# Query and key stacks in two waves, an earlier image load, reordered routing and softmax, and half of the first norm on ScalarE

## The chip, the cores and the metric

The kernel runs on one core of a Trainium2 chip, as one launch. The metric is device time in microseconds of that core, the median of the runs.

## What is computed

One hybrid block on 16 images of 192 channels and 32 x 32 places, all in float32:

```python
# 1. convolutional attention, per image
xn = (x - mean) * rsqrt(var + 1e-5) * ln_g + ln_b       # over the whole image
Q, K, V = (dwconv3x3(grouped_1x1(xn, wp) + bp, wd) + bd for each of q, k, v)   # 8 heads of 24 channels
attn = softmax(K^T Q / alpha)                            # 24 x 24 per head, over channels
x = w_f (V attn) + b_f + xn
# 2. token attention, causal, 6 heads of 32; t is [16, 1024, 192]
t = tokens(x); n = layernorm(t)
o = softmax(mask(q k^T / sqrt(32))) v
t = t + (o W_proj^T + b_proj) W_proj^T + b_proj          # the projection is applied twice
# 3. mixture of 4 experts, top 2 by gate softmax, on layernorm(t)
t = t + sum_e gate_e * (gelu(n w1[e] + b1[e]) w2[e] + b2[e])
out = from_tokens(t)
```

## The kernel before

Two stages follow each other. The first loops over the 16 images; for each it does the convolutional attention, the token attention and the routing of the image's tokens to experts. The second runs over 67 blocks of 512 routed rows, each through the two matrices of one expert, and combines the results. The change touches the first stage alone.

Each engine has its own list of instructions, written out by hand in the order of the code of its block (`block.sync`, `block.gpsimd`, `block.vector`, `block.scalar`, `block.tensor`); semaphores, named after what is finished, are all that orders one engine against another. An engine that waits holds up everything behind it in its list. There is no scheduler.

An image of 1024 tokens is cut into 8 chunks of 128 tokens (`NC`), a *half* is four chunks or 512 tokens (`TPC`, `BANK`). Products that need more precision than one pass gives are made of a high part (ScalarE's rounded copy) and a low part (VectorE's difference). For one image the first stage runs:

- *Channel stage.* Six rounds of convolutions (`conv`, L1513), transposes to tokens, the channel products (`channel_products`, L1546) and their softmax (`channel_logits` L908, `channel_attention` L916), the mixing weights (`mixing`) and, per chunk, the new token rows `t_sb` (`input_and_first_heads` L1573, `last_heads` L1585, added up by `channel_mixed` L961). Beside it VectorE does the routing of the image before (`route`, L1155: gating, second norm, ranks, block numbers, slots), TensorE counts its rows (`counts`, L1712), and GpSimd scatters its 1024 normed rows twice into the expert blocks, in 16 indirect transfers of 128 rows (`send`, L710; line L719).
- *First norm.* VectorE takes the statistics of each chunk (`token_stats`, L925), GpSimd raises the four variances of a half to the power -1/2 (`token_rstd`, L691), VectorE writes the normed rows `xhat` (`normed`, L937, two instructions a chunk), TensorE transposes them (`norm_transposes`, L1589), ScalarE and VectorE make the high and low parts T0, T1, T2 of the transposed rows (`high_channels`, `low_channels`).
- *Queries and keys.* Six products of 128 rows by 512 tokens (`queries_keys`, L1599, in the order `QK_ORDER`), each two heads of queries and of keys for one half: the high part `QKh` by ScalarE (L1434), the low part `QKl` by VectorE (`low_qk`, L955), then the values (`values_of_tokens`, L1613).
- *Stacks.* The scores are one product over 96 rows, high, low and high of the queries (`QS`) against high, high and low of the keys (`KS`). SyncE copies these stacks within SBUF in 24 transfers (`load_queries` L530, `load_keys` L537): first the twelve of heads 0 and 1, after the third low part, then, after the sixth, the twelve of heads 2 to 5, each over all 1024 tokens. In its list come then the next image's load (`load_image`, into memory that the convolutions read, L312), the clearing of its expert blocks (`clear_blocks`), and the 36 windowed loads for its convolutions (`load_windows`).
- *Softmax.* 48 units of one chunk of queries and one head (`SOFT`): scores by TensorE (`query_scores`, L1636), maximum by VectorE (`score_max`, L967), exponential by ScalarE (`exponentials`, L1381), transposes, copies into `PT`, which lies where `QKh` and `QKl` were, and products with the values. Unit n uses as many keys as its chunk may see. Within it VectorE norms the next image, and its first two convolutions run at the end.

Of the kernel before, what the change touches and what calls it, by code (L numbers as in the profile page):

```python
# [5 lines left out]
F32 = mybir.dt.float32  # L6
# [9 lines left out]
P = 128  # L16
# [3 lines left out]
def hybrid_block_kernel(nc, x, ln_g, ln_b, conv_w, conv_bias_row, conv_taps, conv_bias, alpha_rows, w_f_t, b_f,  # L20
# [51 lines left out]
    with ExitStack() as ctx:  # L72
# [78 lines left out]
        rstd = sb("rstd", [P, 2, NC])  # L151
# [109 lines left out]
        def sems(text):  # L261
# [8 lines left out]
        chain, qkT_sb, qkT_sb2, lm_sb, attn_sb, attnT_sb, y_sb, veps, xhat_sb, T_lo, qk_lo, mx_sb, PT_dve, linv_sb, at_sb, o_sb = sems(  # L270
            "chain qkT_sb qkT_sb2 lm_sb attn_sb attnT_sb y_sb veps xhat_sb T_lo qk_lo mx_sb PT_dve linv_sb at_sb o_sb")
        veps2, xhat2_sb, gsub, rowsum_sb, count_sb, slot_sb, table_sb = sems(
            "veps2 xhat2_sb gsub rowsum_sb count_sb slot_sb table_sb")
        xstat, img_veps, xg_sb, xn_sb, xn_flat, wide_sb, rstd_sb, rstd2_sb, tb_sb, img_rstd = sems(
            "xstat img_veps xg_sb xn_sb xn_flat wide_sb rstd_sb rstd2_sb tb_sb img_rstd")
        ring_ld = [sem(f"ring_ld{p}") for p in range(PAIRS)]
        stack_ld = [sem(f"stack_ld{n}") for n in range(4)]
# [182 lines left out]
        def _(sp):  # L460
# [64 lines left out]
            for i in range(B):  # L525
# [4 lines left out]
                def load_queries(j, first, end, signal):  # L530


                    for r, part in enumerate((QKh, QKl, QKh)):
                        sp.dma_start(QS[D * r:D * (r + 1), 2 * first + j:2 * end:2, :].bitcast(F32),
                                      part[D * j:D * (j + 1), first:end, :].bitcast(F32)).then_inc(signal, 16)

                def load_keys(j, first, end, signal):  # L537
                    for r, part in enumerate((QKh, QKh, QKl)):
                        sp.dma_start(KS[D * r:D * (r + 1), 2 * first + j:2 * end:2, :].bitcast(F32),
                                      part[64 + D * j:64 + D * (j + 1), first:end, :].bitcast(F32)).then_inc(signal, 16)  # L540

                sp.wait_ge(qk_lo, NQ * i + QK_ORDER.index((0, 1)) + 1)
                for j in range(2):
                    load_queries(j, 0, 1, stack_ld[j])
                    load_keys(j, 0, 1, stack_ld[j])
                sp.wait_ge(qk_lo, NQ * (i + 1))
                if i:

                    sp.wait_ge(sent, SENT * i)
# [78 lines left out]
        def _(pool):  # L628
# [1314 lines left out]
```

## Time and profile before

| | |
|---|---|
| median of the runs | 3982.9 us (3979.68 to 3985.85, 3 runs) |
| the profiled execution | 3965.39 us, of it span from first to last instruction 3963.7 us |
| TensorE busy | 3247.3 us (82%), mean granted clock 0.907 |
| VectorE busy | 2359.2 us (60%) |
| ScalarE busy | 1838.9 us (46%) |
| GpSimd busy | 1080.2 us (27%) |
| image stage, token store of image 0 to that of image 14 | 252.6 to 2626.6 us, 169.6 us an image |

The profile names engines PE (TensorE), PEld (its weight loads), DVE (VectorE), ACT (ScalarE), POOL (GpSimd) and SP (SyncE, which only issues transfers). L numbers are lines of the kernel before. A shape 128x512 is partitions by elements. Idle time before an instruction is put down to the instruction or transfer whose semaphore came last. A granted clock of 1.00 is 2.4 GHz, 0.50 is 1.2 GHz.

### The profile page before, as it was taken

The page shows a single profiled execution, that of the slowest core. Times are in us where ns is not written, and L with a number is a line of the kernel's source. Part 1 is how long each engine was busy: PE and PEld are TensorE (multiplying, and loading weights), DVE is VectorE, ACT ScalarE, POOL GpSimd, SP SyncE. Part 2 cuts the span into 40 slices and gives each one's busy share as a digit, 9 for nine tenths or more (in the row PEclk, how much of TensorE's full clock was granted, in tenths as well). Part 3 has the DMA queues.
Part 4 walks back from the last instruction along what each step waited for, and adds up shares of the span by engine and source line. Part 5 has one row for each costly group of instructions (what it writes and reads, how often), then busy time and mean ns, then how long its engine had stood idle before and what let it go on. Part 6 is the DMA issues. An engine that isn't in the chain of part 4 may idle for free. (4 is left out here: it accounts for less than half of the span.)

```text
span 3963.7 us, 72989 instructions
## 1 busy us (share of the span) xinstructions
PE 3247.3 (82%) x26642; PEld 2466.7 (62%) x26642; DVE 2359.2 (60%) x5963; ACT 1838.9 (46%) x3868; POOL 1080.2 (27%) x1542
## 2 busy tenths in 40 slices
PE   3787887978779787787878779787499999999996
PEld 1565565555546555565565546555388888888885
DVE  3466565766647566565666647566455566656664
ACT  0345363543626345363543626344355555555553
POOL 1011202112120211202112020211336465555554
PEclk9898898988879898898988889898799999999998
DMA  6344353433533344453433534344123333333333
GB/s 150 96 102 121 95 135 94 100 104 86 144 108 100 88 102 121 99 129 96 102 105 87 142 109 96 88 103 116 41 73 105 107 107 117 99 110 98 115 93 99
DMA packets 213097, 414.47 MB, mean 105 GB/s; under 512 B 66799, under 2 KB 130223, under 8 KB 211673
## 3 DMA queue, kind: packets, MB, share of 16 engines
q1 hardware_dynamic: 188169, 359.44, 34.5%
q0 software_dynamic: 24576, 50.36, 4.2%
q8 instruction: 217, 3.56, 0.4%
q14 instruction: 135, 1.11, 0.1%
HBM read 242.86 MB, written 117.71 MB: 91 GB/s over the span
## 5 line engine op out<-in xcount | busy, mean ns | idle before, releaser
L971 DVE TENSOR_REDUCE minus_max<-ps 128x1 f32<-128x128 f32 (+7 forms) x768 | 576.1, 750 | 509.1 <-PE ps L1649 504.2
L1647 PE MATMUL ps<-KS,QS 96*128 96x512 f32 (+3 forms) x1152 | 429.9, 427 | 296.0 <-DMA KS<-QKl 260.0
L1386 ACT ACTIVATE p_sb<-ps,minus_max 128x128 f32<-128x128 f32 (+7 forms) x768 | 568.5, 742 | 114.3 <-DVE minus_max L971 111.6
L1659 PE MATMUL ps<-ident,p_sb 128*128 128x128 f32 x3456 | 551.8, 285 | 32.3 <-ACT p_sb L1386 9.0
L1273 DVE TENSOR_TENSOR g_lo<-g,g_hi 128x512 fp32r<-128x512 f32 x402 | 317.7, 791 | 350.6 <-ACT g_hi L1476 275.7
L1401 ACT ACTIVATE PT<-ps 128x512 f32<-128x512 f32 (+3 forms) x640 | 341.1, 533 | 393.7 <-PE ps L1659 387.0
L1475 ACT ACTIVATE g<-ps,bcur 128x512 f32<-128x512 f32 x402 | 277.0, 689 | 466.5 <-PE ps L1837 376.8
L1853 PE MATMUL ps<-w_all,g_hi 128*128 x1608 | 439.8, 354 | 12.5 <-ACT g_hi L1476 7.4
L706 POOL COPY inverse_wide<-inverse_sums 128x192 f32<-128x192 f32 x128 | 45.0, 352 | 1480.5 <-DVE inverse_sums L993 1480.5
L1647 PEld LDWEIGHTS ps<-KS,QS 96*128 96x128 f32 x1152 | 215.5, 210 | 356.7 <-DMA KS<-QKl 265.5
L1659 PEld LDWEIGHTS ps<-ident,p_sb 128*128 128x128 f32 x3456 | 383.0, 145 | 81.3 <-issue 33.7
L1530 PE MATMUL ps<-ring,wconv 125*32 125x512 f32 (+1 forms) x3072 | 374.5, 629 | 55.0 <-DMA ring<-padded_scratch 55.0
L719 POOL DMA_INDIRECT routed_rows<-xhat,slot x256 | 250.7, 979 | 415.7 <-issue 415.7
L756 POOL CAST cur<-w_all 128x384 fp32r x536 | 293.0, 593 | 244.0 <-PE ps L1837 243.7
L774 POOL DMA_INDIRECT got<-expert_rows,slot x256 | 260.1, 1016 | 196.7 <-issue 136.0
L1858 PE MATMUL ps<-w_all,g_lo 128*128 x1608 | 298.2, 267 | 17.0 <-DVE g_lo L1273 16.6
L1858 PEld LDWEIGHTS ps<-w_all,g_lo 128*128 128x128 f32 x1608 | 287.5, 189 | 31.5 <-DVE g_lo L1273 28.2
L1853 PEld LDWEIGHTS ps<-w_all,g_hi 128*128 128x128 f32 x1608 | 263.6, 191 | 43.9 <-issue 17.8
L985 DVE COPY PT<-ps 128x512 f32<-128x512 f32 (+3 forms) x512 | 246.5, 482 | 70.9 <-PE ps L1659 70.8
L1476 ACT ACTIVATE g_hi<-ps,bcur 128x512 fp32r<-128x512 f32 x402 | 274.1, 682 | 0.0
L1837 PE MATMUL ps<-X_hi,cur 128*128 128x512 f32 x804 | 262.8, 408 | 1.5 <-DVE X L1282 1.5
L1530 PEld LDWEIGHTS ps<-ring,wconv 125*32 125x32 f32 (+1 forms) x3072 | 96.7, 115 | 260.3 <-issue 247.9
(277 smaller groups left out, 5927.7 us busy)
## 6 DMA issues: line engine op xcount, KB each, us to landing
ring<-padded_scratch SPq DMA_DIRECT2D x576, 204.0 KB
routed_rows<-zero_rows SPq DMA_DIRECT2D x67, 384.0 KB, 7.0
xgt<-routed_rows SPq DMA_DIRECT2D x67, 384.0 KB
expert_rows<-y_rows SPq DMA_DIRECT2D x67, 384.0 KB
QS<-QKh SPq DMA_DIRECT2D x64, 256.0 KB, 4.6
KS<-QKh SPq DMA_DIRECT2D x64, 256.0 KB, 5.0
padded_scratch<-xpad SPq DMA_DIRECT2D x16, 870.0 KB, 4.6
x_sb<-x SPq DMA_DIRECT2D x16, 768.0 KB, 7.5
```

What stands on the lines that cost most here:

```text
L756: g.tensor_copy(cur[r % 2][:, part], w_all[:, bass.ds(expert, 1), part].rearrange("p e f -> p (e f)")).then_inc(cur_sb, 1)
L971: v.tensor_reduce(nmx[:, qc, h:h + 1], score_place(n), AX, ALU.max, negate=True).then_inc(mx_sb, 1)
L1273: v.tensor_tensor(g_lo[:, n % 2, :], g32[:, n % 2, :], g_hi[:, n % 2, :].bitcast(F32), ALU.subtract).then_inc(lo_sb, 1)
L1386: a.activation(p_sb[n % NP][:, 0:P * (qc + 1)], score_place(n), ACT.Exp, bias=nmx[:, qc, h:h + 1], accum_out=ls[:, qc, h:h + 1]).then_inc( ...
L1401: a.activation(PT[h][:, k0:k0 + nb, :], bank(pass_bank(t))[:, 0:P * nb].rearrange("p (k q) -> p k q", q=P), ACT.Copy).then_inc(PT_act, 1)
L1475: a.activation(g32[:, n % 2, :], bank(n % 2), ACT.Gelu, bias=b1)
L1476: a.activation(g_hi[:, n % 2, :], bank(n % 2), ACT.Gelu, bias=b1).then_inc(gelu_sb, 1)
L1530: last = t.matmul(bank(2 * (r % 2) + nh)[W * j:W * (j + 1), :], wconv[s][0:KROWS[s], h, c0:c0 + W], rhs, start=s == 0, stop=s == 1, skip_g ...
L1647: t.matmul(o[:, k0:k0 + keys], QS[0:96, h, P * qc:P * (qc + 1)], KS[0:96, h, k0:k0 + keys], start=True, stop=k0 + keys < P * (qc + 1), ski ...
L1659: last = t.transpose(bank(pass_bank(piece))[:, P * k:P * (k + 1)], p_sb[n % NP][:, P * (k0 + k):P * (k0 + k + 1)], ident[:, :])
L1853: t.matmul(bank(acc_bank(r, tt))[:, 0:2 * C], g_hi[:, n % 2, P * tt:P * (tt + 1)], w2j, start=j == 0, stop=False, skip_group_check=True)
L1858: last = t.matmul(bank(acc_bank(r, tt))[:, 0:C], g_lo[:, n % 2, P * tt:P * (tt + 1)], w2j[:, 0:C], start=False, stop=j == J - 1, skip_grou ...
```

## The change

It has six parts, all in the image stage.

1. The stacks are copied by halves of the tokens instead of by pairs of heads: the first wave has all six heads for tokens 0 to 511, the second those for tokens 512 to 1023. Each has twelve transfers, keys ahead of queries. The first wave starts after the third low part, and `QK_ORDER` now has all three products of half 0 first. The queries of the first wave wait for the transposes of the normed rows and for the scatters, whose memory they overwrite. Scores of chunks 0 to 3 wait for the first wave, those of chunks 4 to 7 for the second.
2. The next image's load and the clearing of its blocks stand ahead of the stacks in SyncE's list; the load still waits for the image's last convolution.
3. Routing comes ahead of the second half of the second norm and of the channel logits on VectorE, ranks and block numbers behind the channel attention; on TensorE the counts come behind the first channel products, and the second attention transpose and mixing each one token group later.
4. GpSimd scatters six chunks, then two, instead of four and four.
5. The first norm's rows of chunks 0 to 3 are written by ScalarE as scale times row plus bias, the bias being minus mean times scale: VectorE makes minus the mean, GpSimd the product. VectorE still writes those of chunks 4 to 7, after all statistics.
6. The products of half 0 wait for T0, T1, T2 one by one; the values of chunks 0 and 1 come ahead of the products of half 1.

```diff
-            rstd = sb("rstd", [P, 2, NC])
+            rstd = sb("rstd", [P, 4, NC])
...
-        QK_ORDER = [(0, 0), (1, 0), (0, 1), (2, 0), (1, 1), (2, 1)]
+        QK_ORDER = [(0, 0), (1, 0), (2, 0), (0, 1), (1, 1), (2, 1)]
-        QK_FIRST = 1
+        QK_FIRST = PAIR_GROUPS
...
-                def load_keys(j, first, end, signal):
+                def load_keys(j, half):
+                    cols = slice(BANK * half, BANK * (half + 1))
                     for r, part in enumerate((QKh, QKh, QKl)):
-                        sp.dma_start(KS[D * r:D * (r + 1), 2 * first + j:2 * end:2, :].bitcast(F32),
-                                      part[64 + D * j:64 + D * (j + 1), first:end, :].bitcast(F32)).then_inc(signal, 16)
+                        sp.dma_start(KS[D * r:D * (r + 1), j:H:2, cols].bitcast(F32),
+                                      part[64 + D * j:64 + D * (j + 1), :, cols].bitcast(F32)
+                                      ).then_inc(stack_ld[half][j], 16)
-                sp.wait_ge(qk_lo, NQ * i + QK_ORDER.index((0, 1)) + 1)
-                for j in range(2):
-                    load_queries(j, 0, 1, stack_ld[j])
-                    load_keys(j, 0, 1, stack_ld[j])
-                sp.wait_ge(qk_lo, NQ * (i + 1))
-                if i:
-                    sp.wait_ge(sent, SENT * i)
-                for j in range(2):
-                    load_queries(j, 1, PAIR_GROUPS, stack_ld[2 + j])
-                    load_keys(j, 1, PAIR_GROUPS, stack_ld[2 + j])
                 if i + 1 < B:
                     load_image(sp, i + 1)
                     clear_blocks(sp, i + 1)
+                for half in range(QC):
+                    sp.wait_ge(qk_lo, NQ * i + PAIR_GROUPS * (half + 1))
+                    for j in range(2):
+                        load_keys(j, half)
+                    if half == 0:
+                        sp.wait_ge(lnT_ps, 4 * (i + 1))
+                        if i:
+                            sp.wait_ge(sent, SENT * i)
+                    for j in range(2):
+                        load_queries(j, half)
+                if i + 1 < B:
                     load_windows(sp, i + 1)
...
-                g.tensor_tensor(rstd[:, 1, ch], rstd[:, 0, ch], minus_half[:, 0:TPC], ALU.pow).then_inc(rstd_sb, 1)
+                ins = g.tensor_tensor(rstd[:, 1, ch], rstd[:, 0, ch], minus_half[:, 0:TPC], ALU.pow)
+                if j == 0:
+                    ins.then_inc(rstd_pw, 1)
+                    pool.wait_ge(rstd_pw, i + 1)
+                    ins = g.tensor_tensor(rstd[:, 3, ch], rstd[:, 2, ch], rstd[:, 1, ch], ALU.mult)
+                ins.then_inc(rstd_sb, 1)
...
-                    send(i - 1, 0, TPC)
+                    send(i - 1, 0, 6)
                 token_rstd(i, 0)
                 token_rstd(i, 1)
                 if i:
-                    send(i - 1, TPC, NC)
+                    send(i - 1, 6, NC)
...
+                    if mv is tmv and k < TPC:
+                        v.tensor_scalar(rstd[:, 2, ch], mv[:, ch, 0], -1.0, None, ALU.mult)
...
                 if step == 1:
+                    routing(i)
+                if step == 2:
                     second_normed(i, 1)
-                if step == 2:
-                    routing(i)
                     gate_weights(i)
...
                     route(i - 1, 1)
-                    route(i - 1, 2)
                 channel_logits(i, 0)
                 if i:
-                    route(i - 1, 3)
+                    route(i - 1, 2)
                 channel_attention(i, 0)
+                if i:
+                    route(i - 1, 3)
...
-                    if k == TPC + 2:
-                        normed(i, 0)
...
+            def first_normed(i):
+                act.wait_ge(rstd_sb, 2 * i + 1)
+                for k in range(TPC):
+                    scale, bias = rstd[:, 1, k:k + 1], rstd[:, 3, k:k + 1]
+                    a.activation(xhat[:, k, 0:C], t_sb[:, k, 0:C], ACT.Identity, bias=bias, scale=scale)
+                    a.activation(xhat[:, k, C:2 * P], t_sb[:, k, P:C], ACT.Identity, bias=bias, scale=scale
+                                 ).then_inc(xhat_sb, 1)
...
                 mixing(i, 1)
+                first_normed(i)
                 high_channels(i, 0)
...
-                if f == 0:
-                    pe.wait_ge(T_lo, 4 * i + 2 * (nh + 1))
-                    pe.wait_ge(T_hi, 4 * i + 2 * (nh + 1))
...
                 for m, (act_part, w_part) in enumerate(qkv):
+                    if f == 0 and m in (0, 3):
+                        pe.wait_ge(T_hi, 4 * i + 2 * nh + 1 + m // 3)
+                    if f == 0 and m in (2, 3):
+                        pe.wait_ge(T_lo, 4 * i + 2 * nh + m - 1)
...
-                if n < H:
-                    pe.wait_ge(stack_ld[h if h < 2 else 2 + h % 2], STACK_LOADS * (i + 1))
+                if qc % TPC == 0 and h < 2:
+                    pe.wait_ge(stack_ld[qc // TPC][h], STACK_LOADS * (i + 1))
...
+                channel_products(i, 0)
                 if i:
                     counts(i - 1)
-                channel_products(i, 0)
...
-                    if k == 0:
-                        attention_transpose(i, 1)
                     if k == 1:
+                        attention_transpose(i, 1)
+                    if k == 2:
                         mixing(i, 1)
...
                 norm_transposes(i, 1)
+                for k in range(2):
+                    values_of_tokens(i, k)
                 for n in range(QK_FIRST, NQ):
                     queries_keys(i, n)
-                for k in range(NC):
+                for k in range(2, NC):
                     values_of_tokens(i, k)
```

In SyncE's list, at the end of one image's stacks, before: QS and KS are the stacks, QKh and QKl the parts that they are copied from, x_sb the next image.

```order
L539 DMA KS<-QKh 32x2x1024 x2
L539 DMA KS<-QKl 32x2x1024
L534 DMA QS<-QKh 32x2x1024
L534 DMA QS<-QKl 32x2x1024
L534 DMA QS<-QKh 32x2x1024
L539 DMA KS<-QKh 32x2x1024 x2
L539 DMA KS<-QKl 32x2x1024
L316 DMA x_sb<-x 96x2x1024
L333 DMA routed_rows<-zero_rows 16x6144 x4
```

The last copies of an image cover all 1024 tokens of two heads, and the load and the clears follow them.

In SyncE's list, at the beginning of one image's stacks, now:

```order
L316 DMA x_sb<-x 96x2x1024
L333 DMA routed_rows<-zero_rows 16x6144 x4
L539 DMA KS<-QKh 32x3x512 x2
L539 DMA KS<-QKl 32x3x512
L539 DMA KS<-QKh 32x3x512 x2
L539 DMA KS<-QKl 32x3x512
L533 DMA QS<-QKh 32x3x512
L533 DMA QS<-QKl 32x3x512
L533 DMA QS<-QKh 32x3x512 x2
L533 DMA QS<-QKl 32x3x512
L533 DMA QS<-QKh 32x3x512
```

Load and clears come first; a copy covers 512 tokens of three heads, and six copies of keys stand ahead of six of queries.

In TensorE's list around the counts, before: ring and wconv are the convolutions, rowsum the routing sums, qkt the transposed channel rows, lm the channel attention.

```order
L1530 MATMUL ps<-ring_1_56,wconv_66 32x512 x4
L1717 MATMUL ps<-rowsum,earlier 128x4
L1718 MATMUL ps<-rowsum,ones_92 128x4
L1555 MATMUL ps<-qkt 64x64 x16
L1530 MATMUL ps<-ring_0_57,wconv_65 32x512 x4
L1530 MATMUL ps<-ring_1_58,wconv_66 32x512 x4
```

Here the channel products stand behind the counts. In the same place now:

```order
L1548 MATMUL ps<-ring_1_56,wconv_66 32x512 x4
L1573 MATMUL ps<-qkt 64x64 x16
L1736 MATMUL ps<-rowsum,earlier 128x4
L1737 MATMUL ps<-rowsum,ones_92 128x4
L1548 MATMUL ps<-ring_0_57,wconv_65 32x512 x4
L1548 MATMUL ps<-ring_1_58,wconv_66 32x512 x4
```

The sixteen products have moved ahead of the two count matmuls.

In GpSimd's list from the end of one image's softmax to the next, before: the scatters write routed_rows, the powers of the first norm rstd.

```order
L699 TENSOR_TENSOR rstd_107<-rstd_107,minus_half 128x4
L306 COPY xn<-xpad 96x1024 x2
L719 DMA routed_rows<-xhat_136,slot 34304x192 x8
L694 TENSOR_TENSOR rstd<-rstd,minus_half 128x4 x2
L719 DMA routed_rows<-xhat_136,slot 34304x192 x8
L732 TENSOR_TENSOR t_sb<-t_sb,bproj_bc 128x1568
```

Eight scatters stand ahead of the two powers and eight behind. In the same place now:

```order
L705 TENSOR_TENSOR rstd_107<-rstd_107,minus_half 128x4
L306 COPY xn<-xpad 96x1024 x2
L725 DMA routed_rows<-xhat_136,slot 34304x192 x12
L695 TENSOR_TENSOR rstd<-rstd,minus_half 128x4
L699 TENSOR_TENSOR rstd<-rstd 128x4
L695 TENSOR_TENSOR rstd<-rstd,minus_half 128x4
L725 DMA routed_rows<-xhat_136,slot 34304x192 x4
L739 TENSOR_TENSOR t_sb<-t_sb,bproj_bc 128x1568
```

Twelve scatters stand ahead of the first power, and the product for the bias lies between the powers.

## Rows read from the trace of the kernel before

**Rows 1.** Waits, whole program: engine, what waited, releaser: us in all, times, longest us.
```profile
PE ps L1647 <- DMA KS<-QKl: 260.0, 52, 7.5
...
DVE lm L911 <- remote: 49.8, 10, 6.4
```

**Rows 2.** Timeline of SyncE's issues, image 8: start us, us, engine, line, what.
```profile
1499.14 0.55 SPq L534 DMA_DIRECT2D QS<-QKh  x1
...
1520.02 0.60 SPq L539 DMA_DIRECT2D KS<-QKl  x1
1520.67 0.85 SPq L316 DMA_DIRECT2D x_sb<-x  x1
1521.56 3.77 SPq L333 DMA_DIRECT2D routed_rows<-zero_rows  x4
```

**Rows 3.** Stretches of image 8: length, busy us (PE, PEld, DVE, ACT, POOL), clock, DMA share, GB/s.
```profile
1510.00:1515.00 5.00, 0.50 (x2) 0.31 (x2) 0.29 (x1) 0.46 (x2) 0.00 (x0) 0.50 0.98 216
...
1525.00:1535.00 10.00, 9.71 (x58) 6.86 (x59) 6.38 (x19) 7.05 (x30) 0.52 (x2) 0.68 0.54 198
```

**Rows 4.** Timeline of TensorE, image 8; in brackets idle us before and its releaser.
```profile
1449.24 0.39 PE L1717 MATMUL ps<-rowsum,earlier 128*128 128x4 f32 x2 [2.48 <-DVE rowsum L1056]
...
1464.70 1.15 PE L1555 MATMUL ps<-qkt 128*64 128x64 f32 x32 [1.00 <-DVE qkt L906]
...
1474.97 0.74 PE L1576 MATMUL ps<-ident,xn 96*128 96x96 f32 x2
...
1477.06 0.58 PE L1576 MATMUL ps<-ident,xn 96*128 96x96 f32 x2
...
1488.10 1.09 PE L1593 MATMUL ps<-ident,xhat 128*128 128x128 f32 x8 [1.63 <-DVE xhat L943]
...
1509.89 0.47 PE L1647 MATMUL ps<-KS,QS 96*128 96x128 f32 x1 [3.32 <-DMA KS<-QKl]
...
1517.79 0.48 PE L1647 MATMUL ps<-KS,QS 96*128 96x128 f32 x1 [7.29 <-DMA KS<-QKl]
...
1524.93 0.48 PE L1647 MATMUL ps<-KS,QS 96*128 96x128 f32 x1 [6.54 <-DMA KS<-QKl]
...
1549.66 0.60 PE L1647 MATMUL ps<-KS,QS 96*128 96x512 f32 x2
```

**Rows 5.** Timeline of VectorE, image 8.
```profile
1448.98 0.21 DVE L1056 TENSOR_REDUCE rowsum<-chosen 128x4 f32<-128x32 f32 x1
...
1469.71 0.28 DVE L911 SCALAR_TENSOR_TENSOR lm<-ps,ralpha,block_mask 128x64 f32<-128x64 f32 x1 [5.65 <-remote]
...
1479.96 0.36 DVE L965 TENSOR_TENSOR t_sb<-ps,bf_bc 128x196 f32<-128x196 f32 x1 [5.89 <-PE ps L1586]
...
1485.91 0.38 DVE L941 TENSOR_SCALAR xhat<-t_sb,tmv,rstd 128x192 f32<-128x192 f32 x1
...
1487.74 0.31 DVE L943 TENSOR_SCALAR xhat<-t_sb,tmv,rstd 128x64 f32<-128x64 f32 x1
...
1498.42 0.69 DVE L958 TENSOR_TENSOR QKl<-ps,QKh 128x512 fp32r<-128x512 f32 x1 [1.27 <-ACT QKh L1434]
...
1525.58 0.29 DVE L971 TENSOR_REDUCE minus_max<-ps 128x1 f32<-128x128 f32 x1 [6.86 <-PE ps L1649]
```

**Rows 6.** Timeline of GpSimd, image 8.
```profile
1461.93 1.07 POOL L719 DMA_INDIRECT routed_rows<-xhat,slot  x1 [19.06 <-issue]
...
1472.56 0.96 POOL L719 DMA_INDIRECT routed_rows<-xhat,slot  x1 [1.95 <-issue]
1483.71 1.04 POOL L694 TENSOR_TENSOR rstd<-rstd,minus_half 128x4 f32<-128x4 f32 x1 [10.19 <-DVE rstd L935]
```

**Rows 7.** Timeline of ScalarE, image 8.
```profile
1502.29 0.33 ACT L1379 ACTIVATE v_sb<-ps 128x192 f32<-128x192 f32 x1 [0.23 <-PE ps L1617]
```

**Rows 8.** DMA issues: what, queue, count, KB each, median us to landing.
```profile
x_sb<-x SPq DMA_DIRECT2D x16, 768.0 KB, 7.5
...
out<-outs_a SPq DMA_DIRECT2D x32, 256.0 KB, 2.8
```

More of the change, by code:

```diff
@@ L269, in hybrid_block_kernel @@
             "conv_sb e_sb mix_sb T_hi qk_hi v_done exp_sb PT_act norm_cp gexp_sb")
-        chain, qkT_sb, qkT_sb2, lm_sb, attn_sb, attnT_sb, y_sb, veps, xhat_sb, T_lo, qk_lo, mx_sb, PT_dve, linv_sb, at_sb, o_sb = sems(
-            "chain qkT_sb qkT_sb2 lm_sb attn_sb attnT_sb y_sb veps xhat_sb T_lo qk_lo mx_sb PT_dve linv_sb at_sb o_sb")
+        chain, qkT_sb, qkT_sb2, lm_sb, attn_sb, attnT_sb, y_sb, veps, xhat_sb, xhat_dve, T_lo, qk_lo, mx_sb, PT_dve, linv_sb, at_sb, o_sb = sems(
+            "chain qkT_sb qkT_sb2 lm_sb attn_sb attnT_sb y_sb veps xhat_sb xhat_dve T_lo qk_lo mx_sb PT_dve linv_sb at_sb o_sb")
         veps2, xhat2_sb, gsub, rowsum_sb, count_sb, slot_sb, table_sb = sems(
             "veps2 xhat2_sb gsub rowsum_sb count_sb slot_sb table_sb")
-        xstat, img_veps, xg_sb, xn_sb, xn_flat, wide_sb, rstd_sb, rstd2_sb, tb_sb, img_rstd = sems(
-            "xstat img_veps xg_sb xn_sb xn_flat wide_sb rstd_sb rstd2_sb tb_sb img_rstd")
+        xstat, img_veps, xg_sb, xn_sb, xn_flat, wide_sb, rstd_pw, rstd_sb, rstd2_sb, tb_sb, img_rstd = sems(
+            "xstat img_veps xg_sb xn_sb xn_flat wide_sb rstd_pw rstd_sb rstd2_sb tb_sb img_rstd")
         ring_ld = [sem(f"ring_ld{p}") for p in range(PAIRS)]
-        stack_ld = [sem(f"stack_ld{n}") for n in range(4)]
+        stack_ld = [[sem(f"stack_ld{half}_{j}") for j in range(2)] for half in range(QC)]
         x_ld, scr_w, t_st, sent, cleared, dram_written = sems("x_ld scr_w t_st sent cleared dram_written")
@@ L981, in blocks_out @@
                             dve.wait_ge(pv_ps, 2 * (NC * i + qc - 1) + (1 if h < 4 else 2))
-                        elif h == 1:
-                            for signal in stack_ld:
+                        if qc % TPC == 0 and n in (1, H * TPC):
+                            for signal in stack_ld[qc // TPC]:
                                 dve.wait_ge(signal, STACK_LOADS * (i + 1))
@@ L1397, in blocks_out @@
                             act.wait_ge(pv_ps, 2 * (NC * i + qc - 1) + (1 if h < 4 else 2))
-                        elif h == 0:
-                            for signal in stack_ld:
+                        if n == 0:
+                            for signal in stack_ld[0]:
                                 act.wait_ge(signal, STACK_LOADS * (i + 1))
@@ L1757, in _ @@
                 norm_transposes(i, 1)
+                for k in range(2):
+                    values_of_tokens(i, k)
                 for n in range(QK_FIRST, NQ):
                     queries_keys(i, n)
-                for k in range(NC):
+                for k in range(2, NC):
                     values_of_tokens(i, k)
```

22 lines of the change are left out of this document (12 added, 10 removed).

## Prediction

> **What bounds the kernel now.** I read the waits of the whole program first, then stretches and timelines of one image, number 8 of 0 to 15; instants below are its own. TensorE's largest single wait is for the stacks QS and KS: 260.0 us in all [rows 1], 16.25 per image. SyncE issues the first copy of them at 1499.14 and the last at 1520.02 [rows 2]; TensorE takes the fourth score at 1524.93, straight out of that wait [rows 4], and VectorE its maximum at 1525.58 [rows 5]. In between the DMA engines are 98% busy at 216 GB/s [rows 3]: the stretch is bound by bytes, and no engine has other work. Ahead of it the image is a chain in which one engine waits for the other: TensorE for the routing sums (2.48 [rows 4]), VectorE for the second logits (5.65 [rows 5]), TensorE for the normed rows (1.63 [rows 4]). So what is saved ahead of the softmax is saved whole, in every image, unless something else comes late. The expert stage behind the 16 images is not touched; it only starts earlier.
>
> **The change, part by part.** All terms are us per image, in the profiled execution.
>
> *Channel stage.* The first products no longer stand behind the counts, nor routing behind the second half of the second norm. Today TensorE stands 2.48 before the counts, since the sums end at 1449.19 [rows 4, 5]. Now the products fill that gap, and the sums come 1.1 earlier, since 1.25 of norm rows moves behind them; the fourth convolution starts about 3.0 earlier. The same shift, taken instruction by instruction through VectorE, puts the second products at 1461.0 instead of 1464.70 [rows 4]: 3.7 earlier. But VectorE begins on the second logits only at 1469.71 [rows 5], 3.9 after these products end (1464.70 + 1.15), while GpSimd issues its scatters. Ten of these waits have no releaser in the profile [rows 1], which does not tell the cause. If the late signal hangs on the scatters, which start only 1.6 earlier (their slots come that much sooner), the logits gain about 2.3, as in some images the signal is not late at all; if it is a lag behind the products, 3.7. I take 2.3 (1.6 to 3.7). Then one token group moves ahead of the wait for the second mixing weights. At the clock of that stretch a group lasts 2.1 (1474.97 to 1477.06 [rows 4]), and it now fills time in which TensorE waits: 2.1 (0 to 2.2). Sum: 4.4 (1.6 to 5.9), for 15 images; image 0 has neither routing nor scatters here.
>
> *First norm.* Eight VectorE instructions, 1485.91 to 1488.05 [rows 5], go to ScalarE, which has nothing there. The way to the first transposes becomes: GpSimd's power (1.04 [rows 6]), one more GpSimd product of four columns with its wait (0.2 to 1.04, that power being the nearest row; I take 0.3), eight ScalarE instructions. A 192-wide ScalarE copy lasts 0.33 [rows 7]: eight at that are 2.6; half of them are only 64 wide and they overlap, so from below 1.6; I take 2.0. From the power at 1483.71 [rows 6] this gives 1487.1 for the transposes' 1488.10 [rows 4]: 1.0 earlier (-0.4 to 1.4). VectorE loses 2.1 and gains one instruction of four columns, 0.17.
> The Trainium skill speaks against this move: "VectorE: DVE Perf Modes", section "The TRN2 errata", gives ScalarE 224 cycles of 1.2 GHz besides one per element when it reads SBUF, exposed between instructions. An estimate by it is 4 x (0.35 + 0.24) = 2.35; the sum would be 0.35 per image worse, 6 us in all.
>
> *Scatters.* GpSimd now issues 12 instead of 8 ahead of the first power. They follow at 1.52 with the pause among them ((1472.56 - 1461.93) / 7 [rows 6]). Twelve from 1460.3 on end near 1478.0; the power would be due at 1483.71 - 4.4 + 0.17 = 1479.5. Just free: I take 0.4 for a second pause (0 to 4). The last four are over before the queries are copied.
>
> *Order of queries and keys.* With all of half 0 ahead of half 1, the third low part no longer waits for the second transposes. Counted on from the first tokens' 1479.96 [rows 5], as if they came no earlier: transposes 1487.1, T0 copied 1488.4, first product, no longer held for all four of its parts, over at 1490.5, the next two 1492.7; on VectorE the rows of chunks 4 to 7, then three low parts to 1494.1. Today the third ends at 1499.11 (1498.42 + 0.69 [rows 5]): 5.0 earlier (3.5 to 5.5), with the 1.0 of the norm in it.
>
> *Two waves.* The same 24 copies and bytes; twelve copies of 192 KB now hold all that chunks 0 to 3 need. From the first issue to the fourth maximum it takes 26.4 today (1499.14 to 1525.58). Half the bytes at today's rate: 2.36 MB / 216 GB/s = 10.9. From below: twelve issues of 0.6 [rows 2] are 7.6 with their gaps, and the last lands 2.8 later, like a 256 KB store with rows of 2 KB [rows 8]: 10.4. I take 11.0, and 1.2 for four scores: 12.2, which is 14.2 less. Image 8 is above the mean: its three long waits alone are 3.32 + 7.29 + 6.54 = 17.2 [rows 4] for 16.25. So 13.2 (12.0 to 14.0). The second wave is queued right behind and should land where the last copy lands today, some 13 into the softmax; chunk 4 is first scored 24 into it (1549.66 [rows 4]). Covered.
>
> *Next image's load and clears.* They move from 1520.67 and 1521.56 [rows 2] to the end of the convolutions, near 1457. Their issues, 0.85 and 3.77, lie where SyncE waits for the low parts anyway; with 7.5 for the image to land [rows 8] they are done near 1468, long before the first stack copy. Nothing, unless they hold the scatters (below).
>
> *Softmax.* Its first 10 us run at a mean granted clock of 0.68 of 2.4 GHz, after TensorE had been idle, and TensorE is busy 9.71 of them [rows 3]. It will wait for 2 to 4, not for 17; I take 1.0 (0 to 3).
>
> **Sum.** 4.4 - 0.4 + 5.0 + 13.2 + 1.0 = 23.2 for 15 images; image 0: 5.0 + 13.2 + 1.0 = 19.2. Together 15 x 23.2 + 19.2 = 367. The profiled execution took 3965.4 (span 3963.7); the median of the runs is 3982.9, 17.5 more. 3965.4 - 367 = 3598 for an execution like it, 3982.9 - 367 = **3616** for the median. With several small ends at once this case reaches 3675, with several large ones 3560.
>
> **Rivals.**
> 1. *Every term at its good end*: the late signal follows the products, the clock stays up, the wave is bound by its issues. 1.5 + 0.4 + 0.8 + 2.0 = 4.7 more: 3616 - 70 = 3546. For it: rows of 2 KB land fast [rows 8]. Against: two of the four hang on causes that I can't see.
> 2. *GpSimd becomes the bound.* Image load and clears now run beside the twelve scatters. If the pauses grow by about what the load lasts (7.5 [rows 8]), the first power comes 4 late and the queries, which wait for all scatters, 2: 15 x 6 = 90, 3706. For it: GpSimd has only 1.5 to spare, as computed. Against: the pause is short today [rows 6].
> The Trainium skill ("DMA: Bandwidth & Descriptors", section "Queues, rings and completion order") has each DMA engine take turns between queues, a packet at a time, so that scatters would be slowed by these transfers but not held to their end. By that the price is nearer to half, 3660; no row of before shows the two together.
> 3. *The waves are none*: rows of half the length cost as much each as the long ones, so that the first wave lands only when all does today. Then the 12.2 won by halving are gone: 3616 + 16 x 12.2 = 3811. Against: [rows 8].
> 4. *Slower than before*: beside image and clears the scatters take turns so badly that each needs over 3.5 for 1.52. Twelve then hold the first power by more than 12 x 1.93 = 23.2, and the change loses. At 4.0 each it is 30 per image, 7 more than is won: 3982.9 + 15 x 7 - 19.2 = 4069. Against: it takes three times what these transfers last.
>
> **How the numbers follow.** Forecast 0.62 (3560 to 3675), rival 1 0.13, rival 2 0.16, rival 3 0.05, rival 4 0.03, a tie at today's time 0.01. The range takes in the forecast's own, rival 1 at 3546 and rival 2 at 3706, and leaves about 0.15 out: 3540 to 3715. A difference of 0.2%, 8 us, is about what a measurement of this kernel can tell from none: faster 0.95, same 0.02, slower 0.03.
>
> **What the profile after would show.** If right: the token stores follow each other some 23 closer; TensorE's wait for the stacks falls from 260 to between 30 and 60 in all, the 2.48 before the counts to a few tenths; first stack issue to fourth maximum takes 12. If GpSimd binds, ScalarE's norm rows wait for GpSimd, and the pauses between scatters are longer. If the waves are none, first issue to fourth maximum stays over 20. The prediction is wrong if the second wave is waited for at chunk 4, if the softmax takes longer than today from the fourth maximum on, or if the expert stage changes.

## The result and the profile after

The changed kernel takes 3758.6 us (median of 10 runs, 3743.0 to 3782.4) where the kernel before, beside it on the same chips, took 3991.2 (3979.1 to 4015.2): a ratio of 0.9425, interval 0.9396 to 0.9453. The direction was forecast with 0.95 and came; 3616 and the range up to 3715 were missed. 233 us were won, 367 had been promised. The profiled execution took 3740.4 (span 3738.7) against 3965.4, 225 less; the text below accounts for these 225.

A table by stage shows where they came from: means of images 1 to 15 in the two traces, instants of the same instructions taken from each. "Start" of an image is the end of the attended tokens of the one ahead.

| stretch of one image | before | after | won | forecast |
|---|---|---|---|---|
| start to first tokens | 38.8 | 32.8 | 6.0 | 4.4 |
| first tokens to fourth (last VectorE step ahead of the first power) | 4.2 | 4.7 | -0.5 | 0 |
| that step to GpSimd's power | 0.1 | 3.2 | -3.1 | -0.4 |
| power to first norm transposes | 4.4 | 4.6 | -0.2 | 1.0 |
| transposes to third low part | 11.4 | 8.1 | 3.3 | 4.0 |
| first stack issue to fourth maximum | 24.9 | 15.1 | 9.8 | 13.2 |
| fourth maximum to image end | 86.3 | 86.5 | -0.3 | 1.0 |
| image | 170.0 | 155.1 | 14.9 | 23.2 |

15 x 14.9 + 10.9 for image 0 - 9.9 for the stage behind the images (1161.3 before, 1171.2 after) = 225.

The waits of the whole program, the view of [rows 1], here the changed kernel's:
```profile
PE ps L1666 <- DMA QS<-QKh: 87.6, 32, 3.9
PE ps L1611 <- ACT xhat L1384: 80.4, 16, 13.0
...
PE ps L1736 <- DVE rowsum L1064: 10.8, 16, 7.3
...
DVE lm L917 <- remote: 30.9, 9, 3.9
...
DVE w_all L1238 <- DMA w_raw<-w: 5.7, 1, 5.7
...
ACT xhat L1383 <- POOL rstd L699: 180.6, 16, 17.3
```
The 260.0 for the stacks are down to 87.6 (the prediction wanted 30 to 60). A new wait has come: the norm's rows, now ScalarE's, stand behind GpSimd, 17.3 at the longest, and TensorE behind them 13.0, where its wait for these rows in image 8 had been 1.63 [rows 4].

Image 8 of the changed kernel, the timelines of SyncE, VectorE, GpSimd, ScalarE and TensorE, as in [rows 2, 4 to 7]:
```profile
1374.29 1.29 SPq L539 DMA_DIRECT2D KS<-QKh  x2
...
1383.94 0.93 SPq L533 DMA_DIRECT2D QS<-QKh  x1
1384.92 1.93 SPq L539 DMA_DIRECT2D KS<-QKh  x2
...
1356.53 0.36 DVE L973 TENSOR_TENSOR t_sb<-ps,bf_bc 128x196 f32<-128x196 f32 x1 [3.96 <-issue]
...
1388.80 0.98 DVE L979 TENSOR_REDUCE minus_max<-ps 128x1 f32<-128x128 f32 x3 [2.76 <-PE ps L1668]
...
1361.82 1.04 POOL L695 TENSOR_TENSOR rstd<-rstd,minus_half 128x4 f32<-128x4 f32 x1 [3.13 <-DVE rstd L943]
1362.94 0.20 POOL L699 TENSOR_TENSOR rstd<-rstd 128x4 f32<-128x4 f32 x1
...
1363.17 0.55 ACT L1383 ACTIVATE xhat<-t_sb,rstd 128x192 f32<-128x192 f32 x1 [9.25 <-POOL rstd L699]
1363.63 0.42 ACT L1384 ACTIVATE xhat<-t_sb,rstd 128x64 f32<-128x64 f32 x1
...
1365.93 0.42 ACT L1384 ACTIVATE xhat<-t_sb,rstd 128x64 f32<-128x64 f32 x1
...
1366.41 1.71 PE L1611 MATMUL ps<-ident,xhat 128*128 128x128 f32 x8 [1.90 <-ACT xhat L1384]
...
1385.12 0.45 PE L1666 MATMUL ps<-KS,QS 96*128 96x128 f32 x1 [3.07 <-DMA QS<-QKh]
...
1388.15 0.47 PE L1666 MATMUL ps<-KS,QS 96*128 96x128 f32 x1 [2.45 <-DMA QS<-QKh]
```
Two terms of the sum can be read here. Eight rows on ScalarE last from 1363.17 to 1366.35, 3.2 and not 2.0. And the first wave, issued from 1374.29 to 1384.87, has its fourth maximum (the third of that row) at about 1389.5, 15.2 after the first issue and not 12.2. The DMA issues, here the first copy and then the eleventh and twelfth, with the time from issue to landing as the last number:
```profile
KS<-QKh SPq DMA_DIRECT2D x1, 192.0 KB, 2.7
...
QS<-QKl SPq DMA_DIRECT2D x1, 192.0 KB, 3.9
QS<-QKh SPq DMA_DIRECT2D x1, 192.0 KB, 4.2
```
So the twelfth, issued 9.65 after the first, lands at 13.8.

Image 8 is one of those in which GpSimd was in time. In image 4 it was not. Its scatters and its power, then ScalarE, then TensorE:
```profile
720.03 1.07 POOL L725 DMA_INDIRECT routed_rows<-xhat,slot  x1 [16.86 <-issue]
728.05 0.97 POOL L725 DMA_INDIRECT routed_rows<-xhat,slot  x1 [6.96 <-issue]
729.33 0.96 POOL L725 DMA_INDIRECT routed_rows<-xhat,slot  x1 [0.30 <-issue]
...
738.56 0.98 POOL L725 DMA_INDIRECT routed_rows<-xhat,slot  x1 [1.94 <-issue]
...
742.38 0.96 POOL L725 DMA_INDIRECT routed_rows<-xhat,slot  x1 [0.30 <-issue]
743.37 1.04 POOL L695 TENSOR_TENSOR rstd<-rstd,minus_half 128x4 f32<-128x4 f32 x1
...
744.72 0.55 ACT L1383 ACTIVATE xhat<-t_sb,rstd 128x192 f32<-128x192 f32 x1 [17.26 <-POOL rstd L699]
...
747.96 0.47 PE L1611 MATMUL ps<-ident,xhat 128*128 128x128 f32 x1 [13.01 <-ACT xhat L1384]
```
Every seventh scatter is preceded by a pause, of 1.94 when nothing else runs. Here the first pause of the image is 6.96. The windows of the same instants (length, busy times, clock, DMA share, GB/s) show what ran in it, the image load and the clears, issued from 717.33 to 720.12:
```profile
724.00:725.00 1.00, 1.00 (x10) 0.94 (x9) 0.86 (x4) 0.00 (x0) 0.00 (x0) 1.00 1.07 440
725.00:726.00 1.00, 0.41 (x3) 0.11 (x2) 0.93 (x3) 0.00 (x0) 0.00 (x0) 1.00 0.15 43
726.00:727.00 1.00, 0.47 (x4) 0.20 (x4) 0.45 (x2) 0.00 (x0) 0.00 (x0) 1.00 0.06 25
```
Most of it is over at 725.1 or so, but not all: in 726 to 728 one row of a clear and one packet of the scatter (the software queue q0) are still under way.
```profile
q1 hardware_dynamic: 2, 0.02, 2.9%
q0 software_dynamic: 1, 0.00, 0.0%
```
In the trace's records of the DMA engines the clear's last row ends at 726.97, and the last packet of the scatter issued at 720.03 at 726.98; the next scatter starts at 728.05, 1.07 later. This holds throughout: in the 14 traces, the kernel before included, 448 pauses have no other GpSimd instruction in them, they last from 1.93 to 8.94, and each ends 0.93 to 1.82 after the last packet of the scatter just ahead. So the seventh scatter waits until those in flight have landed. With nothing else in flight a scatter lands 1.97 after its issue; here it took 6.95.

Whether a pause falls into the transfers changes from image to image: 16 scatters and a pause every seventh repeat after 7 images, and in this trace images 4 and 11 are the worst (power 11 late), 7 and 14 next.

### The profile page after: what moved, and what is told of

Same layout as the page of the kernel before. It is cut to its first block and busy times, and to the rows that moved or that the text cites. A ratio compares the mean times of both kernels' runs of the same rounds, so it can differ in the third digit from the quotient of the medians.

```text
span 3738.7 us, 73037 instructions
## 1 busy us (share of the span) xinstructions
PE 3211.6 (86%) x26642; PEld 2450.7 (66%) x26642; DVE 2323.2 (62%) x5851; ACT 1888.2 (51%) x3996; POOL 1077.0 (29%) x1558
## 5 line engine op out<-in xcount | busy, mean ns | idle before, releaser
L1666 PE MATMUL ps<-KS,QS 96*128 96x512 f32 (+3 forms) x1152 | 428.4, 429 | 125.9 <-DMA QS<-QKh 87.6
L1548 PE MATMUL ps<-ring,wconv 125*32 125x512 f32 (+1 forms) x3072 | 356.6, 604 | 59.9 <-DMA ring<-padded_scratch 59.9
L1874 PEld LDWEIGHTS ps<-w_all,g_hi 128*128 128x128 f32 x1608 | 264.7, 192 | 49.8 <-issue 20.1
```

The lines of the kernel that those rows point to most:

```text
L1548: last = t.matmul(bank(2 * (r % 2) + nh)[W * j:W * (j + 1), :], wconv[s][0:KROWS[s], h, c0:c0 + W], rhs, start=s == 0, stop=s == 1, skip_g ...
L1666: t.matmul(o[:, k0:k0 + keys], QS[0:96, h, P * qc:P * (qc + 1)], KS[0:96, h, k0:k0 + keys], start=True, stop=k0 + keys < P * (qc + 1), ski ...
L1874: t.matmul(bank(acc_bank(r, tt))[:, 0:2 * C], g_hi[:, n % 2, P * tt:P * (tt + 1)], w2j, start=j == 0, stop=False, skip_group_check=True)
```

## The experiments

Ratios are to the kernel before, run beside each. The time behind the images is left out where traces are compared, since it differs by itself: 1171 and 1200 us in two traces of the same changed kernel.

**The changed kernel again**, the base for the runs beside it. 

> The changed kernel itself once more, as the base for the runs beside it: 3745 to 3790 us (3758.6 was the median), a ratio of 0.940 to 0.945 to the kernel before. Its expert stage, of the same code, shows how far that stage differs by itself from one run to the next (1161 us in the trace before, 1171 to 1195 in the traces of the changed kernel and its variants).

3774.0, ratio 0.9424 (0.9401 to 0.9446), image 155.3.

**Load and clears behind the stacks.**
```diff
-                if i + 1 < B:
-                    load_image(sp, i + 1)
-                    clear_blocks(sp, i + 1)
                 for half in range(QC):
...
+                if i + 1 < B:
+                    load_image(sp, i + 1)
+                    clear_blocks(sp, i + 1)
```


> The changed kernel with the next image's load and the clears behind the stack copies again, as before; twelve scatters still go ahead of the first power. Theory A (the load and the clears, 2.3 MB issued just ahead of the scatters, hold a scatter's pause until they have landed): the longest pause falls from 8.0 to about 2.9 us, first tokens to first norm transposes from a mean of 12.5 to about 9.8, and the time from 3758.6 to 3705-3725 us. Rival B (twelve scatters are too many by themselves): the distance stays at 12 or more and the time within 8 us of 3758.

3899.5, ratio 0.9735 (0.9712 to 0.9758): 124 us above the changed kernel by the ratios ((0.9735 - 0.9425) x 4006), and the last image ends 138 later in the trace (2706.0 for 2567.5), which neither theory had. The pauses are as A said (2.9 from the start of one scatter to that of the next, at most 3.6, for 8.0 in the changed kernel), and the power's mean lateness falls from 3.2 to 0.9. But the first maximum of chunk 4 comes 34.5 after the fourth maximum instead of 25.0. VectorE's waits in this run, where the changed kernel has 7.3 in all for its image loads, say why:
```profile
DVE pstat L808 <- DMA x_sb<-x: 133.0, 16, 9.3
```
In the softmax VectorE works out the next image's statistics; with the softmax some 10 earlier and the load queued behind the second wave, it stands in front of the load, and the softmax behind it. The prediction put the load's move at nothing. It is the part on which the two waves depend.

**The clears alone behind the stacks**, the load early. 

> The changed kernel with the clears alone (1.5 of the 2.3 MB) behind the stack copies; the image load stays early. Theory A (transfers that are in flight hold the scatters' pause): the load is over some 5 us earlier than load and clears together, the longest pause falls from 8.0 to 3-4 us, first tokens to first norm transposes from 12.5 to 10.7 as with both moved; and theory L (in the run with both moved, chunk 4 was scored 34.5 instead of 25.0 us after the fourth maximum because VectorE's statistics of the next image stood and waited for its load) gives 25.0 again here. Together 1.8 x 15 = 27 us faster: 3720-3740 if the changed kernel is at 3758. If it is the clears and not the load for which the softmax waited, 34 us again and 3890.

3751.7, ratio 0.9376 (0.9357 to 0.9396), 22 us under the changed kernel beside it. A and L both hold: the first maximum of chunk 4 at 25.0, power late by 1.0 in the mean, first tokens to transposes 10.6. GpSimd in image 4:
```profile
714.45 1.06 POOL L725 DMA_INDIRECT routed_rows<-xhat,slot  x1 [16.86 <-issue]
718.93 0.96 POOL L725 DMA_INDIRECT routed_rows<-xhat,slot  x1 [3.42 <-issue]
```
The windows of the same instants:
```profile
714.00:716.00 2.00, 0.63 (x21) 0.66 (x23) 1.16 (x4) 0.32 (x1) 1.06 (x1) 1.00 1.02 252
716.00:717.00 1.00, 1.00 (x22) 0.93 (x17) 0.41 (x2) 0.00 (x0) 0.00 (x0) 0.80 0.44 121
717.00:718.00 1.00, 1.00 (x6) 1.00 (x6) 0.46 (x4) 0.44 (x2) 0.00 (x0) 0.50 0.04 6
```
Without the clears the load's last packet ends at 716.4, but the last of the scatter issued at 714.45 only at 717.8; the next scatter starts 1.1 after that. The pause follows the scatter's landing and not the end of the load.

**Eight scatters ahead of the power.**
```diff
-                    send(i - 1, 0, 6)
+                    send(i - 1, 0, TPC)
...
-                    send(i - 1, 6, NC)
+                    send(i - 1, TPC, NC)
```


> The changed kernel with eight scatters ahead of the first power and eight behind it, as before; the load and the clears stay early. Theory A: a long pause still shows (5 to 8 us), but eight scatters are over by 37 to 40 after the image's start, so first tokens to first norm transposes falls to about 9.8; the eight behind the power end some 14 after it and hold the first query copies in some images by 1 to 2: 3710-3735 us. Rival B (the count by itself): 3700-3715, with no long pause needed to explain it. If neither counts: within 8 us of 3758.

3752.3, ratio 0.9384 (0.9358 to 0.9411). The power is late by 0.8 instead of 3.2, but first issue to fourth maximum goes from 15.1 to 17.6. SyncE's waits name it; line 553 is the wait for the scatters ahead of the query copies, and the changed kernel has no such row:
```profile
SPq L553 <- DMA routed_rows<-xhat,slot: 39.1, 15, 3.9
```
What is won at the norm is given back at the stacks: the image takes 154.5 for 155.1.

**The first norm on VectorE again.**
```diff
-                first_normed(i)
...
+                    if k == TPC + 2:
+                        normed(i, 0)
```


> The changed kernel with the first norm's rows of chunks 0 to 3 on VectorE again, without the extra product and the negated mean. The prediction's step (ScalarE is 1.0 us per image quicker): 16 us slower, 3775 us. Theory from the trace after (eight ScalarE rows take 3.2 us and not 2.0, so nothing was won): 0.2 to 0.5 us per image quicker, 3748-3756 us. Where the rows are held by GpSimd, both kernels wait alike.

3754.9, ratio 0.9379 (0.9358 to 0.94); the last image ends at 2562.7 in the trace, 2567.5 and 2569.8 in the two of the changed kernel, so 0.3 to 0.5 per image. The prediction's step falls. Power and transposes, in image 4, where GpSimd is late, and in image 8:
```profile
739.22 1.04 POOL L695 TENSOR_TENSOR rstd<-rstd,minus_half 128x4 f32<-128x4 f32 x1
...
742.57 1.97 PE L1605 MATMUL ps<-ident,xhat 128*128 128x128 f32 x8 [11.91 <-DVE xhat L944]
...
1353.87 1.04 POOL L695 TENSOR_TENSOR rstd<-rstd,minus_half 128x4 f32<-128x4 f32 x1 [2.26 <-DVE rstd L936]
...
1357.90 1.09 PE L1605 MATMUL ps<-ident,xhat 128*128 128x128 f32 x8 [1.63 <-DVE xhat L944]
```
That is 3.35 and 4.03, where ScalarE's way took 4.59 or 4.60 in every image.

**The second wave held until the fourth maximum.**
```diff
+                    if half:
+                        sp.wait_ge(mx_sb, NU * i + 4)
```


> The changed kernel with the second wave of stack copies held until the fourth maximum. Theory C (the first wave's 12 copies land one after the other, 2.7 us after the first issue and then about 1.0 us apart, and the second wave, queued behind, takes nothing from them): first issue to fourth maximum stays at 15.1, and the time stays at 3758, up to 10 us more in the last image, whose expert weights come later. Rival D (the second wave shares the DMA engines with the first and delays its end): first issue to fourth maximum falls to 12-13 and the time by 30 to 45 us, to 3715-3730.

3766.9, ratio 0.9406 (0.9391 to 0.9421); first issue to fourth maximum 14.9. C holds: the second wave costs the first 0.2.

**All copies awaited before the first score**, otherwise unchanged.
```diff
+                if n == 0:
+                    for half in range(QC):
+                        for j in range(2):
+                            pe.wait_ge(stack_ld[half][j], STACK_LOADS * (i + 1))
```


> The changed kernel with the same 24 stack copies in the same order, but TensorE's first score waits for all of them. Theory C (the copies with rows of 1 KB move as many bytes per us as the longer ones of before; the first half is over at 13.8 after the first issue, all at 24.5): first issue to fourth maximum 25.7, about what it was before (24.9), 10.6 more than now: 16 x 10.6 = 170 us slower, 3930-3950. The prediction's step (half of the copies cost 11.0 and 1.2 for the scores, 13.2 less than whole): 210 us slower, 3970. If the second wave cost the softmax something in the changed kernel: less than 150.

3940.1, ratio 0.9851 (0.983 to 0.9872), 171 us above the changed kernel by the ratios ((0.9851 - 0.9424) x 4000). First issue to fourth maximum is 26.5; TensorE's first score of image 8:
```profile
1491.16 0.44 PE L1670 MATMUL ps<-KS,QS 96*128 96x128 f32 x1 [17.10 <-DMA QS<-QKh]
```
So the splitting is worth 26.5 - 15.1 = 11.4 per image. The same bytes in the longer copies of before needed 24.9. Of the 1.6 between them cutting the rows costs little: in the mean of images 1 to 15 the last copy lands 24.6 after the first issue, before 24.2. The rest is that here all four scores come behind the last landing, before only the fourth ([rows 4], 1524.93). (The rows are of 2 KB, 512 tokens of 4 bytes, and 4 KB before; the text above says 1 KB.)

**TensorE kept busy while it waits for the stacks.**
```diff
+                if n < 2:
+                    for _ in range((14, 6)[n]):
+                        t.matmul(bank(3), wqa_hi[:, 0:P], wqa_hi[:, 0:BANK], start=True, stop=True)
```


> The changed kernel with 20 matrix products into a bank that is overwritten later, 14 while TensorE waits for the first stack copies and 6 while it waits for the next, so that it stands idle for no longer than about 1 us; what is computed stays the same. In the changed kernel the granted clock is 0.5 from the first scores to 4 to 8 us into the softmax, as before. If that clock costs time (the prediction gave it 1.0 us per image, not seen): the clock stays at 1.0, chunk 4 is scored 22.5-24 instead of 25.0 us after the fourth maximum, 15 to 40 us faster, 3720-3743. If VectorE and ScalarE set the pace there: within 8 us of the changed kernel.

3758.9, ratio 0.9393 (0.9371 to 0.9415); the last image ends at 2569.2 and the image takes 155.3, both as in the base beside it (2569.8, 155.3). Image 8: the wait, the first two us of the softmax and the next six, of this run and then of the changed kernel:
```profile
1376.80:1384.80 8.00, 6.81 (x41) 5.57 (x40) 0.29 (x1) 1.78 (x6) 0.00 (x0) 1.00 0.97 215
1384.80:1386.80 2.00, 1.70 (x16) 1.39 (x16) 1.41 (x6) 1.39 (x8) 0.00 (x0) 1.00 1.01 209
1386.80:1392.80 6.00, 6.00 (x36) 4.03 (x34) 3.64 (x10) 3.79 (x17) 0.52 (x2) 0.51 0.99 217
```
```profile
1380.30:1388.30 8.00, 2.48 (x19) 2.16 (x18) 0.29 (x1) 1.78 (x6) 0.00 (x0) 0.72 0.99 216
1388.30:1390.30 2.00, 2.00 (x12) 1.87 (x12) 1.24 (x5) 1.06 (x6) 0.00 (x0) 0.50 1.02 219
1390.30:1396.30 6.00, 5.76 (x39) 3.98 (x38) 4.19 (x14) 4.38 (x21) 0.52 (x2) 0.69 0.98 215
```
In image 8 the full clock was kept through the wait, and fell all the same two us later. In five of the images 1 to 14 (2, 6, 7, 10 and 14) it did not fall at all; the same six us of image 7:
```profile
1236.60:1242.60 6.00, 5.48 (x43) 3.66 (x43) 4.58 (x14) 5.19 (x22) 0.52 (x2) 1.00 0.97 216
```
In those five the first maximum of chunk 4 comes 23.6 after the fourth maximum, in the other nine 25.5, in the base beside it 24.7 (images 1 to 14). So half the clock costs the changed kernel about 1.1 per image, and VectorE and ScalarE alone do not set the pace there. Filling the idle time still wins nothing, since in the nine images the half clock comes later and lasts longer, 6.8 us in the mean for 5.9. Why it fell in nine and not in five is not shown.

**The channel stage in its old order** (counts ahead of products, routing behind the norm's second half, the mixing weights after one token group). 

> The changed kernel with the order of the channel stage as before: counts ahead of the first products, routing behind the second half of the second norm, the second mixing weights after one token group instead of two. In the changed kernel the way from an image's start to its first tokens is 32.8 us, 6.0 shorter than before. Theory A (what is won ahead of the scatters is partly given back, since GpSimd then holds the first norm): the way goes back to 38 or more, but first tokens to first norm transposes falls from 12.4 to 9.5-10.5, so that only 3 to 4 us per image are lost: 45-60 us slower than the changed kernel, 3805-3835. Rival: the 6.0 count whole, 90 us, 3850-3865.

3837.5, ratio 0.962 (0.9594 to 0.9645): 78 us above the changed kernel by the ratios ((0.962 - 0.9424) x 3997); start to first tokens 38.6, the image 160.4 for 155.3. A's discount was too large: of 5.5 lost at the tokens 5.1 are lost in the image. The two waits that the old order brings back (the first 49.8 before [rows 1] and 30.9 in the changed kernel, the second 45.5 and 10.8):
```profile
DVE lm L917 <- remote: 51.4, 9, 8.1
...
PE ps L1735 <- DVE rowsum L1064: 45.5, 16, 8.5
```

**Three waves**, on top of the clears alone behind the stacks.
```diff
+        WAVES = (0, 2, TPC, NC)
...
-                    cols = slice(BANK * half, BANK * (half + 1))
+                    cols = slice(P * WAVES[half], P * WAVES[half + 1])
```


> As the run with the clears alone behind the stacks, and the first wave cut in two: twelve copies of 96 KB for chunks 0 and 1, twelve of 96 KB for chunks 2 and 3, twelve of 192 KB for chunks 4 to 7. Theory C (a wave costs its issues, 0.6 us each, or its bytes at 200 GB/s, whichever is longer, and 2.7 us from an issue to its landing): 11 x 0.65 + 2.7 + 1.2 = 11 us from first issue to fourth maximum instead of 15.1, and 50-65 us less than the run beside it, 3665-3690. Rival: copies with rows of 512 bytes cost nearly as much as those of 1 KB, or chunk 2 waits for the second of the three: less than 25 us won, 3710 or more.

3684.6, ratio 0.921 (0.9188 to 0.9233), 67 under the two waves beside it. First issue to fourth maximum is 10.7. C holds with the right constants: the copies of 96 KB go out 0.65 apart, land 2.2 after their issue, and 11 x 0.65 + 2.2 + 1.2 = 10.6. (Their rows are of 1 KB, 256 tokens of 4 bytes, not of 512 bytes.)
```profile
KS<-QKh SPq DMA_DIRECT2D x128, 96.0 KB, 2.2
```
In its last image VectorE stands before the expert weights, which SyncE issues behind the stacks; in the changed kernel that wait was 5.7:
```profile
DVE w_all L1239 <- DMA w_raw<-w: 16.0, 1, 16.0
```

**Combined**: three waves, clears behind, the norm on VectorE, and VectorE's copies of the expert weights from unit 34 on. 

> The run in three waves, with the first norm's rows on VectorE and, in the last image, VectorE's copies of the expert weights from score unit 34 on instead of 20 (there unit 24 came 39.4 instead of some 25 us after the fourth maximum, behind a wait for these weights). Sum of the single steps: 14 for the last image and 0.3-0.5 per image for the norm, 19-22 us less than three waves alone: 3660-3668. If the late weights only move their wait: 3675-3685.

3656.0, ratio 0.9157 (0.9135 to 0.9178), the fastest kernel of the study, 340 us under the kernel before. By the ratios it is (0.921 - 0.9157) x 4000 = 21 below three waves alone, as added up.

**The same with ten scatters ahead of the power.** 

> As the combined run, with ten scatters ahead of the first power instead of twelve. Theory A (twelve end at 36.4 to 40.3 after the image's start, the power is due at 38.4; eight behind the power hold the query copies by 2.5, four don't): ten are over ahead of the power in every image, six behind it are over ahead of the queries: first tokens to first norm transposes 9.3 in every image instead of 10.3 in the mean, first issue to fourth maximum within 0.5 of the run beside it; 8-15 us faster. Rival: the queries are held as with eight: within 6 us or slower.

3665.0, ratio 0.9168 (0.9146 to 0.9191): no gain, and A falls. The power is late by 0.3 for 1.2, but first issue to fourth maximum goes from 10.9 to 12.3; the wait of the run with eight is back:
```profile
SPq L553 <- DMA routed_rows<-xhat,slot: 22.4, 14, 3.5
```
The scatters have two deadlines, the power and the query copies, and what is moved out of the way of one stands in the way of the other.

## Why the prediction was wrong, and where it was right

The mean image gained 14.9 of 23.2. The steps in the order of what they missed, per image:

- **Two waves**, 13.2 forecast, 9.8 measured. Mis-sized: the first wave was taken as bytes at today's rate, 11.0 from the first issue. It has a start (2.7 until the first copy lands) that is not halved with the bytes, and it lands at 13.8; that its rows are half as long costs little (0.4 for all 24 copies). This is 2.9 of the 3.4 missed; the other 0.5 is the mean before, 24.9 where the sum supposed 12.2 + 13.2 = 25.4. The lower bound of the same paragraph, issues and one landing, has the right form; with the measured issues and landing it is 9.65 + 4.2 + 1.2 = 15.1. Rival 3, waves that are none, is refuted: one wave of the same copies costs 11.4 more.
- **Scatters**, -0.4 forecast, -3.1 measured. The step that failed is "Just free: I take 0.4", together with "Nothing, unless they hold the scatters". They did hold them. It took the pauses as they were before; a pause lasts until the scatters in flight have landed, and beside load and clears that took 6.95 from the issue instead of 1.97. This is rival 2's mechanism, and its first half: the power was late, the query copies were not, since in the changed kernel only four scatters are left behind the power. With load and clears away 0.9 of the lateness remained, so 2.3 is contention and the rest is the number of twelve.
The Trainium skill ("DMA: Bandwidth & Descriptors", section "Queues, rings and completion order") has the engines take turns between queues. The trace of image 4 agrees in part: the scatter's packets begin 4.3 after its issue, 2.8 later than without other transfers, and among the last of the clears' rows (13 of 64 begin later); they were not held until all was over, but the scatter landed only with the last of the clears.
- **First norm**, 1.0 forecast, -0.2 measured, in all images the same. The nearest row, a copy out of PSUM, was 0.33; these rows, out of SBUF with scale and bias, have 0.77 to a pair, 3.2 for eight. The estimate by the Trainium skill ("VectorE: DVE Perf Modes", section "The TRN2 errata"), 2.35, pointed the right way and is still short of it.
- **Softmax**, 1.0 forecast, -0.3 measured. The price was near (1.1 for the whole half clock, by the run with TensorE kept busy), the step "It will wait for 2 to 4, not for 17" gave nothing: with the shorter waits TensorE ran at half the clock for 5.7 us behind the fourth maximum, 5.9 before (images 1 to 14). 0.4 of the miss is the last image, 6 longer: the wait of 5.7 for the expert weights, queued behind a second wave that now lands inside the softmax. No step had that wait.
- **Order of queries and keys**, 4.0 without the norm forecast, 3.3 measured. The trace shows the mechanism, 0.7 smaller; no run undoes this part alone.
- **Channel stage**, 4.4 forecast, 6.0 measured: above its own upper end, 5.9. The late signal ([rows 1], 49.8) and the counts' wait went down as described; restoring the order restores both and costs 5.1. Of the 6.0, 0.5 is not kept, as the first tokens moved more than the fourth, on which the norm waits.

The terms that fell short sum to 9.9 (3.4 + 2.8 + 1.2 + 1.3 + 0.7 + 0.5, with the tokens as the last), less 1.6 from the channel stage: 8.3, 15 times 124; image 0 missed another 8.3, and the stage behind the images was 9.9 longer, which the changed kernel's second trace (1200) marks as a difference between runs: the medians are 233 apart, about as much as the ends of the last image (2802.4 - 2567.5 = 235). Together 142 of 367.

"Nothing" for the move of load and clears was wrong in both directions. The load's move saves 9.5 per image which the two waves would otherwise lose again, and the two moves together cost 2.3 through the scatters; the clears' move saves nothing. Of the rivals, 1 is refuted by three of its four good ends, and 4 by the scatters' pace, 1.27 beside the load. Rival 3 was also priced too low: it took the 12.2 that were to be left for the 13.2 that were to be won, so it should have stood at 3827.

## What to carry to other kernels

When a wait in front of a stage is shortened, list what arrives during the stage by its own clock (here the next image and the expert weights): it must come earlier by as much, and what is moved earlier has new neighbours, which must be checked for engines that wait, as GpSimd here, until their own transfers have landed among the others. Price a wave of copies as issues, plus the landing of the last, with the bytes as a bound on the rate, and never as a share of the whole. A chain with two deadlines, like the scatters here, is tuned by removing what lengthens it rather than by moving the cut.

## What had not been expected of the hardware

GpSimd's scatters pause before every seventh until those in flight have landed: 1.94 alone, 3.42 and 6.96 with 0.8 or 2.3 MB of other copies in flight, and each ended 0.93 to 1.82 after the last packet of the scatter ahead. With TensorE kept busy through the wait ahead of the softmax, the granted clock still fell from 1.00 to 0.50 behind it in nine of 14 images, for 6.8 us in the mean, and stayed at 1.00 in five. ScalarE's rows with scale and bias from SBUF last 0.55 and 0.42 for 192 and 64 columns, so that a third of the columns costs three quarters of the time.
